# Two-layer attention tower on one core: the transposes of the opening, the function table and GpSimd's order before the fourth tile

### What does this kernel compute?

```python
e = jnp.stack([tbl_f[ids[:, f]] for f in range(40)], axis=1)      # (512, 40, 32)
res, outs = e, []
for wq, wk, wv, cw in layers:                                     # two layers, 200 outputs each
    phi = jnp.einsum('bfk,bgk->bkfg', e * wk, res * wq)
    alpha = jax.nn.softmax(phi, axis=2)                           # over f
    x = alpha * jnp.transpose(e * wv, (0, 2, 1))[:, :, :, None]
    res = jnp.einsum('bkc,cj->bjk', x.reshape(512, 32, -1), cw[0])
    outs.append(res)
z = jnp.concatenate(outs, axis=1).sum(axis=-1)                    # (512, 400)
h = jnp.concatenate([z, dense_ctx], axis=1)
h = jnp.maximum(h @ W_top1 + b_top1, 0.0)
h = jnp.maximum(h @ W_top2 + b_top2, 0.0)
y = h @ W_top3
```

### Which lines change?

Block 0's gathers count on two semaphores: the first 32 fields on `first_rows_in`, the other 8 on `rows_in`. TensorE transposes the first 32 fields when the first semaphore is full and the other 8 when the second is; ScalarE still splits the rows only when all have landed. ScalarE computes one throwaway exponential of a constant as soon as the loads are in, which loads its function table there. On GpSimd the order at n = -1 is now the diagonal of tile 0, the weights of tile 2 and the arguments of tile 3; it was the arguments of tile 3, the weights of tile 2, and the diagonal at the end of the step. The three operations that prepare octet 0's `wd` (L356, L433, L362) come one step later.

```diff
--- before.py
+++ after.py
@@ -24,12 +24,27 @@
 FIRST, LAST = -9, TILES + 11
 GATHER_STEPS = 18
 EMB_STEP = 20
+F0_FIRST = 32
+
+
+def rows_by(t):
+    return 16 * (F * (t + 1) - F0_FIRST)
+
+
 A, R, V = range(3)
 IDENT, SEL, MASK_K, MASK_F, SIGN, SELZ, FOLD, CONSTS = 0, 128, 192, 208, 216, 220, 280, 312
 
 
 def tile(n):
     return 0 <= n < TILES
+
+
+def octet_wd(n, ahead):
+    o = octet_at(n, ahead - 1)
+    if o == 0:
+        return o
+    o = octet_at(n, ahead)
+    return None if o == 0 else o
 
 
 def octet_at(n, ahead):
@@ -127,6 +142,7 @@
         b1 = sb("b1", [P, H1 // P])
         b2 = sb("b2", [P, H2 // P])
         w3 = sb("w3", [P, H2 // P])
+        warm = sb("warm", [P, 1])
 
         spare = e1[0][:, :, :, :].rearrange("p b i g -> p (b i g)")
         w1 = spare[0:HG, 0:4 * H1].rearrange("p (c n) -> p c n", c=4)
@@ -165,6 +181,7 @@
         signed = sem("signed")
         mask_w_ready = sem("mask_w_ready")
         rows_in = sem("rows_in")
+        first_rows_in = sem("first_rows_in")
         emb_turned = sem("emb_turned")
         emb_ready = sem("emb_ready")
         rows_split = sem("rows_split")
@@ -286,14 +303,15 @@
             pool.memset(vsel[:, :, :, :], 0.0).then_inc(vsel_cleared, 1)
             pool.wait_ge(ids_in, 16)
 
-            def gather(t, lo, hi):
+            def gather(t, lo, hi, landed):
                 for f in range(lo, hi):
                     pool.indirect_dma_start(
                         out=rows[:, f, :], out_offset=None, in_=dram[f"tbl_{f}"],
                         in_offset=bass.IndirectOffsetOnAxis(ap=ids_sb[:, t, f:f + 1], axis=0),
-                    ).then_inc(rows_in, 16)
-
-            gather(0, 0, F)
+                    ).then_inc(landed, 16)
+
+            gather(0, 0, F0_FIRST, first_rows_in)
+            gather(0, F0_FIRST, F, rows_in)
             pool.wait_ge(loads_in, LOADS)
             pool.wait_ge(vsel_cleared, 1)
             pool.tensor_tensor(mask_w[:, :, :], field_t[:, :].unsqueeze(2).to_broadcast([P, 2 * NI, FB]),
@@ -319,13 +337,8 @@
                                    mask_w[:, :, :].unsqueeze(1).to_broadcast([P, GROUPS, 2 * NI, FB]),
                                    ALU.mult).then_inc(vsel_ready, 1)
 
-            def step(n):
-                if tile(n - 1):
-                    if n == 1:
-                        pool.wait_ge(mask_w_ready, 1)
-                    spread_v(n - 1)
-                if tile(n + 4):
-                    m = n + 4
+            def below0_times_r(m):
+                if tile(m):
                     w = ways[m // OCT % 2]
                     pool.wait_ge(best_ready, m // OCT + 1)
                     need(pool, turned0, m - 1)
@@ -336,18 +349,32 @@
                     pool.tensor_tensor(x0[m % 2], x0[m % 2],
                                        w[:, R, m % OCT, :].unsqueeze(2).to_broadcast([P, F, F]),
                                        ALU.mult).then_inc(args0_ready, 1)
-                if tile(n + 3):
-                    m = n + 3
+
+            def weigh0(m):
+                if tile(m):
                     pool.wait_ge(norm0_ready, m + 1)
                     pool.tensor_tensor(x0[m % 2], x0[m % 2],
                                        ways[m // OCT % 2][:, V, m % OCT, :].unsqueeze(1).to_broadcast([P, F, F]),
                                        ALU.mult).then_inc(weighed0, 1)
+
+            def step(n):
+                if tile(n - 1):
+                    if n == 1:
+                        pool.wait_ge(mask_w_ready, 1)
+                    spread_v(n - 1)
+                if n == -1:
+                    spread_diag(0)
+                    weigh0(n + 3)
+                    below0_times_r(n + 4)
+                else:
+                    below0_times_r(n + 4)
+                    weigh0(n + 3)
                 if tile(n + 2):
                     m = n + 2
                     pool.wait_ge(res_copied, m + 1)
                     need(pool, r1_spread, 2 * m)
                     pool.tensor_tensor(r1[:, :], res[:, m % RING, :], wq1[:, :], ALU.mult).then_inc(r1_ready, 1)
-                o = octet_at(n, 5)
+                o = octet_wd(n, 5)
                 if o is not None:
                     pool.wait_ge(wd_spread, 2 * (o + 1))
                     if o == 0:
@@ -355,7 +382,7 @@
                     w = wd[o % 2][:, :, :, :].rearrange("p t h f -> p t (h f)")
                     pool.tensor_tensor(w, w, field_d[:, :, :].rearrange("p h f -> p (h f)").unsqueeze(1).to_broadcast([P, OCT, 2 * F]),
                                        ALU.mult).then_inc(wd_scaled, 1)
-                o = octet_at(n, 3)
+                o = octet_wd(n, 3)
                 if o is not None:
                     pool.wait_ge(wd_top, o + 1)
                     w = wd[o % 2][:, :, :, :].rearrange("p t h f -> p (t h) f")
@@ -374,8 +401,8 @@
                     if r == 1:
                         pool.wait_ge(rows_split, 2 * (t + 1))
                         pool.wait_ge(emb_turned, t + 1)
-                    gather(t + 1, (r - 1) * F // GATHER_STEPS, r * F // GATHER_STEPS)
-                if tile(n + 1):
+                    gather(t + 1, (r - 1) * F // GATHER_STEPS, r * F // GATHER_STEPS, rows_in)
+                if tile(n + 1) and n >= 0:
                     spread_diag(n + 1)
 
             for n in range(FIRST, LAST):
@@ -426,7 +453,7 @@
                     for h in range(2):
                         dve.stream_shuffle(wd[o % 2][:, :, h, :], emb[:, at_o:at_o + OCT, :],
                                            [KH * h + k % KH for k in range(K)]).then_inc(wd_spread, 1)
-                o = octet_at(n, 4)
+                o = octet_wd(n, 4)
                 if o is not None:
                     dve.wait_ge(wd_scaled, o + 1)
                     need(dve, wd_ready, o)
@@ -463,6 +490,7 @@
         @block.scalar
         def _(act):
             act.wait_ge(loads_in, LOADS)
+            act.activation(warm[:, :], sign, ACT.Exp)
 
             def keep_emb(t):
                 act.wait_ge(emb_turned, t + 1)
@@ -471,7 +499,8 @@
                 act.copy(emb[:, :, :], wide_emb.rearrange("p (f t) -> p t f", t=BLOCK_TILES)).then_inc(emb_ready, 1)
 
             def split_rows(t):
-                act.wait_ge(rows_in, 16 * F * (t + 1))
+                act.wait_ge(first_rows_in, 16 * F0_FIRST)
+                act.wait_ge(rows_in, rows_by(t))
                 need(act, vt_turned, t)
                 for h in range(2):
                     act.copy(rows_i[:, :, h, :].rearrange("p i (k f) -> p i k f", f=FB),
@@ -600,8 +629,13 @@
             pe.wait_ge(pads_cleared, 3)
 
             def turn_emb(t):
-                pe.wait_ge(rows_in, 16 * F * (t + 1))
+                if t == 0:
+                    pe.wait_ge(first_rows_in, 16 * F0_FIRST)
+                else:
+                    pe.wait_ge(rows_in, rows_by(t))
                 for f in range(F):
+                    if t == 0 and f == F0_FIRST:
+                        pe.wait_ge(rows_in, rows_by(0))
                     for g in range(GROUPS):
                         at_g = slice(g * K, (g + 1) * K)
                         last = pe.matmul(wide_emb[at_g, f * BLOCK_TILES:(f + 1) * BLOCK_TILES], rows[:, f, :],
```

### What did one profiled run look like?

The page is one execution under the profiler, slowest core; times in us unless marked ns, Lnnn a source line. Parts: engine busy times, 40 slices in busy tenths (PEclk is TensorE's granted clock), DMA queues, the critical chain, the costliest instruction groups (busy, mean ns, idle before and its releaser), DMA issues.

```text
span 2783.9 us, 89650 instructions
## 1 busy us (share of the span) xinstructions
PE 2617.7 (94%) x40592; PEld 1978.7 (71%) x40592; DVE 1998.2 (72%) x1698; ACT 1834.5 (66%) x2138; POOL 1905.3 (68%) x984
## 2 busy tenths in 40 slices
PE   1599999999999999999999999999999999999966
PEld 1477777777777777777777777777777777777742
DVE  0387877678777787677778787767778787777640
ACT  0377777676767777677767777677667777677630
POOL 6878777676767878676667878666666767676400
PEclk9899999999999999999999999999999999999976
DMA  1011232232323233232323333322323333233332
GB/s 35 12 60 57 67 93 81 83 92 83 96 83 93 84 100 88 75 96 83 92 75 96 95 89 92 93 77 81 100 80 85 91 91 90 86 92 92 88 108 78
DMA packets 136297, 231.94 MB, mean 83 GB/s; under 512 B 16635, under 2 KB 103483, under 8 KB 135916
## 3 DMA queue, kind: packets, MB, share of 16 engines
q1 hardware_dynamic: 130796, 223.56, 27.3%
q0 software_dynamic: 5120, 2.63, 0.6%
HBM read 213.02 MB, written 13.11 MB: 81 GB/s over the span
## 4 chain that ended last, share of the span: by engine, by line
PE 76%; DVE 7%; DMA 6%; ACT 6%; POOL 3%; issue 3%; ACTq 0%; POOLq 0%
PE bank_r L631 18%; PE wide L647 18%; PE bank_r L658 13%; PE bank_q L671 10%; PE wide L622 6%; DVE e L393 4%; ACT e L489 4%; PE bank_z L700 3%; DMA inv_bc<-inverse 3%; PE bank_q L679 2%; DMA inverse<-inv 2%; PE bank_q L688 2%; POOL rows L291 1%; DVE inv L439 1%; ACT bank_i L496 1%
## 5 line engine op out<-in xcount | busy, mean ns | idle before, releaser
L393 DVE TENSOR_TENSOR e<-e,bank_i 128x2000 f32<-128x2000 f32 x512 | 1145.8, 2238 | 519.0 <-ACT bank_i L496 519.0
L489 ACT ACTIVATE e<-wide 128x1600 f32<-128x1600 f32 x640 | 963.8, 1506 | 308.8 <-PE wide L647 305.8
L647 PE MATMUL wide<-xr,diag 32*128 32x200 f32 x10240 | 616.1, 354 | 28.7 <-ACT e L489 12.3
L631 PE MATMUL bank_r<-cw,x0t 128*128 128x200 f32 x3328 | 633.5, 341 | 3.3 <-ACT x0t L510 3.3
L631 PEld LDWEIGHTS bank_r<-cw,x0t 128*128 128x128 f32 x3328 | 555.2, 190 | 64.2 <-issue 60.2
L647 PEld LDWEIGHTS wide<-xr,diag 32*128 32x128 f32 x10240 | 421.4, 184 | 214.6 <-issue 111.7
L658 PE MATMUL bank_r<-e,consts 128*32 128x200 f32 x10240 | 511.2, 336 | 4.1 <-ACT res L529 3.5
L342 POOL TENSOR_TENSOR x_pad<-x_pad,ways 128x1600 f32<-128x1600 f32 x128 | 462.3, 3612 | 1.5 <-DVE x_pad L447 1.5
L305 POOL TENSOR_TENSOR diag<-wd,consts 128x1280 f32<-128x1280 f32 x128 | 307.0, 2399 | 227.3 <-PE wide L647 226.9
L671 PE MATMUL bank_q<-e,vsel 128*32 128x200 f32 x8192 | 452.3, 339 | 10.3 <-ACT stage L539 8.2
L496 ACT COPY bank_i<-inv_bc 128x400 f32<-128x400 f32 x512 | 254.6, 497 | 308.5 <-DMA inv_bc<-inverse 166.1
(11 more groups left out here) (64 smaller groups left out, 1798.3 us busy)
## 6 DMA issues: line engine op xcount, KB each, us to landing
inv_bc<-inverse SPq DMA_DIRECT2D x512, 200.0 KB, 3.2
cw<-in_cw SPq DMA_DIRECT2D x320, 312.5 KB
inverse<-inv SPq DMA_DIRECT2D x128, 100.0 KB
rows<-in_tbl,ids_sb POOLq DMA_INDIRECT x160
cw<-in_cw SPq DMA_DIRECT2D x1, 1200.0 KB, 6.3
e<-in_w SPq DMA_DIRECT2D x1, 800.0 KB
e<-in_w SPq DMA_DIRECT2D x1, 512.0 KB
consts<-in_consts SPq DMA_DIRECT2D x1, 156.0 KB, 2.2
```

Of the source, the lines that this page charges most:

```text
L393: dve.tensor_tensor(part, part, inv_ps.unsqueeze(1).to_broadcast([P, NI, 2 * G1]), ALU.mult).then_inc(norm1_ready, 1)
L489: act.activation(e1[n % 2][:, :, i, :], wide[:, :, 0:2 * G1], ACT.Exp).then_inc(exp1_ready, 1)
L631: last = pe.matmul(res_ps, x0t[:, c, :], cw0[:, c, :], start=c == 0, stop=c == TCHUNKS - 1)
L647: last = pe.matmul(wide[:, b, h * G1:(h + 1) * G1], diag[at_b, h, i, :, :].rearrange("p k f -> p (k f)"), xr[n % 2][at_b, h, :], start=Tru ...
```

### What were the times without the change?

| | |
|---|---|
| time, median of 3 | 2795.68 us (2788.31, 2795.68, 2797.04) |
| the profiled execution | 2785.66 us, span 2783.9 us |
| TensorE busy | 2617.7 us (94%) |
| VectorE / ScalarE / GpSimd busy | 72% / 66% / 68% |
| chain that ended last | PE 76%, DVE 7%, DMA 6%, ACT 6%, POOL 3%, issue 3% |

### What was predicted before the run?

The prediction took TensorE (94% busy) to pace the full pipeline, fed until 114.45 us by a serial opening. First argument matmuls at 108.1 save 6.3 us: 2795.7 - 6.3 = 2789.4 us, predicted as 2789, range 2781 to 2795.

### What happened to the run time?

The kernel needs nearly the same time, 0.26% less.

The changed kernel took 2785.15 us (median of 6 executions, 2780.6 to 2789.1) where the kernel before took 2793.41 us (median of 6, 2787.47 to 2797.04): a ratio of 0.9974, with a 95% interval of 0.9963 to 0.9985. (The ratio is estimated from all executions; the two medians alone stand at 0.9970.) That is 8.3 us between the medians; the interval holds everything from 4 to 10 us. Executions of one program differ among themselves by 8.5 us (the changed kernel) and 9.6 us (before). The profiled execution took 2780.6 us, with a span of 2778.8 us, 5.1 us under the span of before.

What follows compares the result with a forecast made beforehand.

Steps and rivals of the forecast that it cites:

- All the transposes but the last eight fields' go under the gathers, and the table load leaves the chain, 7.0 us: In the opening: GpSimd's first product moves from 63.55 to about 56.6 us, 7.0 us earlier.
- The last wait of the first argument matmuls moves from the diagonal to ScalarE's copy, behind the fourth tile's exponential: Before the first argument matmuls: the diagonal is early; exponential (1.53 us) and copy (1.55 us) follow products ending near 105.0.
- The third tile's weights start at 95.7 us, and so the first argument matmuls at 108.1: On GpSimd: weights 10 us earlier than 105.68, argument matmuls at 108.1 instead of 114.45, a saving of 6.3 us.
- Nothing behind takes the saving back: After the first argument matmuls: GpSimd's next pair and weights also come 6.4 us earlier, so the saving holds.
- What the opening saves stays saved: From the opening to the end: all later work is unchanged, so the opening's saving should remain at the end.
- The total of 2789 us, and most likely a change within 0.3%: Whole kernel: 2789 us; chances 0.30 faster by over 0.3%, 0.65 within it, 0.05 slower.
- The feared other side: TensorE idles some 7 us, returns at lower clock, late fourth tile starves second step: 2798 us; chance of slower 0.05.

### Why was the prediction right in its range and wrong in its sum?

**The main cause of the measured gain** is the opening. Transposing 32 of the 40 fields under the last eight gathers, and loading ScalarE's table early, starts GpSimd's first product at 56.94 instead of 63.55 us. The second layer's first reciprocal of sums then comes 4.27 us earlier (3.81 in a second trace of the same program). The gain is there before the body starts: with the early transposes and load alone the same point was 5.67 us early and the kernel took 2782.94 us; with GpSimd's new order alone it was 0.96 us late and the kernel took 2790.01 us, both against 2791.4. The new order earns nothing and gives part of the opening's gain back.

**All the transposes but the last eight fields' go under the gathers, and the table load leaves the chain, 7.0 us: right, a little over-sized.** It was 6.61. The prediction allowed 0.5 us for 32 remaining transposes. The instructions that remain are 64, since the 320 are eight for each of 40 fields (its 256 and 32 do not add up to 320), and they took 1.08 us. In a kernel that kept only the early table load, GpSimd's first product was 1.6 us early, of which the load is 1.3. The Trainium skill, "ScalarE: Activation LUTs", section "What ACT_TABLE_LOAD costs", gives about 1283 ns for the load; the 1.28 us of this trace agree.

**The last wait of the first argument matmuls moves from the diagonal to ScalarE's copy, behind the fourth tile's exponential: right.** The diagonal is done at 96.1 us; the matmuls wait until 109.90 for the copy, which ran at 108.23. Taking that exponential behind the copy let the copy run at 101.84 us and brought the first reciprocal to 121.07 us, from 126.97.

**The third tile's weights start at 95.7 us, and so the first argument matmuls at 108.1: this step failed.** The sum moved the time of the normalised values with the rest, as if the third tile's exponential came 7 us earlier too. It came 5.24 us earlier (before, then the changed kernel):

```profile
96.86 1.54 ACT L560 ACTIVATE x_pad<-x_pad 128x1600 f32<-128x1600 f32 x1
```

```profile
91.62 1.54 ACT L589 ACTIVATE x_pad<-x_pad 128x1600 f32<-128x1600 f32 x1
```

The normalised values were ready 4.2 us after the end of that exponential in both kernels, not 3 as the prediction has it. The exponential stands on ScalarE behind the copy of the result of the first tile's product with `cw0`, and that product, 26 matmuls on TensorE, took 6.43 us before, 7.63 in the changed kernel's first trace and 6.81 in its second. The granted clock over it, in windows cut to it (columns: window, length, busy time and count of PE, PEld, DVE, ACT, POOL, granted clock, DMA share, GB/s), of the kernel before, the changed kernel, and the kernel with the early transposes and load alone:

```profile
90.17:96.60 6.43, 6.43 (x26) 6.12 (x26) 0.00 (x0) 0.00 (x0) 6.35 (x3) 0.72 0.00 0
```

```profile
83.73:91.36 7.63, 7.63 (x26) 7.32 (x26) 0.00 (x0) 0.00 (x0) 7.55 (x3) 0.60 0.00 0
```

```profile
83.41:88.08 4.67, 4.67 (x26) 4.36 (x26) 0.00 (x0) 0.00 (x0) 4.59 (x3) 1.00 0.00 0
```

The third weights therefore started at 97.40 us (96.65 in the second trace), 1.7 us after the forecast: 1.2 us are this product, most of the rest is the over-sized opening. The fourth tile's exponential started at 106.79 (106.05) instead of 105.0, and the matmuls at 109.90 (109.17) instead of 108.1.

**Nothing behind takes the saving back: this failed too, by less.** GpSimd's next pair of products and weights came 4.84 us early (109.45 for 114.29, 115.25 for 120.09), not 6.4. And the 16 argument matmuls and the 12 behind them took longer than before, at a lower granted clock (before, then both traces of the changed kernel; the count in the window takes in four matmuls that follow):

```profile
114.45:119.15 4.70, 4.70 (x32) 4.00 (x32) 0.00 (x0) 1.50 (x1) 4.62 (x2) 0.66 0.01 3
```

```profile
109.90:114.88 4.98, 4.98 (x32) 4.28 (x32) 3.86 (x9) 1.50 (x1) 4.90 (x2) 0.62 0.02 3
```

```profile
109.17:115.18 6.01, 6.01 (x32) 5.08 (x32) 3.85 (x9) 1.50 (x1) 5.93 (x3) 0.50 0.01 3
```

The saving at the first reciprocal came to 4.3 (3.8) us where 6.3 had been summed. Part of the loss goes with GpSimd's new order, as the traces side by side show (us; "early by" is against before):

| GpSimd's order, and what else ran | first product on GpSimd early by | TensorE idle ahead of the argument matmuls | those 16 and the next 12 | first reciprocal early by | lost between |
|---|---|---|---|---|---|
| old, kernel before | 0 | 3.51 | 4.70 | 0 | 0 |
| old, table load alone | 1.60 | 3.52 | 4.75 | 1.54 | 0.06 |
| old, early transposes and load | 6.69 | 3.50 | 4.83 | 5.67 | 1.02 |
| new, opening as before | 0.46 | 4.82 | 5.66 | -0.96 | 1.42 |
| new, octet preparation as before | 6.58 | 7.24 | 6.01 | 4.40 | 2.18 |
| changed kernel, first trace | 6.61 | 7.25 | 4.98 | 4.27 | 2.34 |
| changed kernel, second trace | 6.52 | 7.24 | 6.01 | 3.81 | 2.71 |

Under the old order TensorE idles 3.5 us ahead of these matmuls and they take 4.7 to 4.8 us; under the new order it idles 4.8 to 7.2 us and they take 5.0 to 6.0. With the fourth tile's exponential taken behind the copy, TensorE idled 1.73 us and they took 4.81 us. That the longer idling is the reason is inferred from these numbers, one trace each, not shown by a run that changes it alone.

**What the opening saves stays saved: borne out by the times, not shown by the traces.** The changed kernel's lead over before stayed between 3.1 and 4.8 us over all 128 tiles in the first trace, and shrank to -0.6 in the second. In all seven traces, of the changed kernel and of its variants, it was smaller at the last tile than at the first, but the trace they are compared with was a quick execution of the kernel before, so the traces do not say how much of this belongs to the body. Granted clock moves such amounts about in one and the same program: 268 matmuls late in the body took 14.42 us in one trace and 16.69 in the other, at clocks of 0.91 and 0.75. The 16 matmuls of the MLP's second layer took 8.83 us before, 7.13 in the changed kernel's first trace and 8.83 in its second.

**The total of 2789 us, and most likely a change within 0.3%: right, and in part by luck.** The measured 2785.15 us lay 4 us under the forecast, and 0.26% under before by the ratio, 0.30% between the medians. The prediction took off 6.3 us from a median of three, 2795.68, where six executions had 2793.41 and thirty 2792.0 (nine on another chip had 2788.65): a base at least 2 us too high and a saving 2 us too large, two errors that cancel. The range, 2781 to 2795, holds the time of before as well, so it does not test the mechanism. Of the 8.3 us between the medians of the first six executions each, some 4 are the opening as the traces show it. The rest is not shown to belong to the change, since repeated executions of the same two programs gave 3.5 us and all of them together 5.3.

**The feared other side, a TensorE idle for 7 us that comes back at its lower clock and starves the second step: half true.** TensorE did idle 7.25 us ahead of the first argument matmuls. It started them at the lower clock, as it had before after 3.5 us of idling (16 matmuls in 1.72 us both times), and ran slowly for longer, by the 0.3 and 1.3 us above. The second step was not starved: its reciprocal came 18.95 us after the first's, in both kernels.

### What carries over to other kernels?

Work that waits for the last of many gathers can be split so that only the last few lie behind the wait; here it was worth some 5.3 us at GpSimd's first product, and an early table load 1.3. When an engine's order is changed so that one result comes early, look for the result that comes late in exchange, and at what stands behind its consumer in the consumer's own fixed order: here the diagonal was done almost 14 us before the matmuls that read it could start, and the exponential of a tile not yet needed held back a copy that was. A change of a few microseconds in 2790 should be read at a fixed point near the place it acts on and in a second trace of the same program, because executions alone spread over almost 10 us.

### What did the runs show of the hardware that had not been expected?

The clock that TensorE is granted after an idle stretch is not a property of the program. The same 26 matmuls, behind some 15 us of idling and 13 transposes, took 6.43 us in the kernel before, 7.63 and 6.81 in two traces of the changed kernel, and 4.67, 4.67, 6.56, 6.48 and 6.58 in the kernels with the early transposes and load alone, with GpSimd's new order alone, with the changed kernel's octet preparation put back, with the table load alone, and with the fourth tile's exponential behind the copy. In three of them (new order alone, table load alone, exponential behind the copy) the second step took 20.6 us instead of 18.95, and its first 12 matmuls with `cw0` took 3.98, 3.33 and 3.98 us, where they took 2.30 in the trace of before. These differences are as large as what the experiments were to tell apart.

The transposes stopped after 222 or 223 of them in all eight traces, for 0.7 to 1.7 us (1.47 before, 1.05 in the changed kernel), with "issue" as the releaser and all data there; under the gathers this stop costs nothing. Its cause was not looked into.
